# Second attention: which engine multiplies the probabilities by the reciprocal of their sum

## The diff under test

In the second attention (`gated`) the reciprocal of head n no longer releases GpSimd. VectorE waits for its own reciprocal to be written, multiplies the two blocks of probabilities itself and then releases TensorE; GpSimd's `normalise` is called in the first attention only. The number format, the buffers and the order of everything else stay as they were.

```diff
                 def inverse(n):
                     dve.wait_ge(exp_done, n + 1)
-                    dve.reciprocal(rinv[:, n % 4, :], rsum[:, n % 4, :]).then_inc(rinv_ready, 1)
+                    m = dve.reciprocal(rinv[:, n % 4, :], rsum[:, n % 4, :])
+                    if not gated:
+                        m.then_inc(rinv_ready, 1)
+                        return
+                    v = vown.up(m)
+                    dve.wait_ge(vown.sem, v)
+                    for i, (c0, c1) in enumerate(((0, P), (P, 3 * P))):
+                        m = dve.tensor_scalar(prob[:, n % NPROB, c0:c1], prob[:, n % NPROB, c0:c1],
+                                              rinv[:, n % 4, i:i + 1], None, ALU.mult)
+                    m.then_inc(prob_ready, 1)
...
                 for n in range(NH + LAG + 6):
-                    if 1 <= n < NH + 1:
+                    if not gated and 1 <= n < NH + 1:
                         normalise(n - 1)
                     for b, k in steps_at(n):
                         rope(b, k)
```

## The computation

```python
def _L1_attn_ref(x, w_qkv, w_o, q_norm_w, q_norm_b, k_norm_w, k_norm_b):
    H, KV, D = (16, 4, 128)
    ...
    q = _layernorm(q, q_norm_w, q_norm_b)
    k = _layernorm(k, k_norm_w, k_norm_b)
    ...
    q = _rope(q, cos, sin)
    k = _rope(k, cos, sin)
    ...
    scores = jnp.einsum('bhqd,bhkd->bhqk', q, k) / math.sqrt(D)
    causal = jnp.tril(jnp.ones((S, S), bool))
    scores = jnp.where(causal[None, None], scores, -jnp.inf)
    attn = jax.nn.softmax(scores, axis=-1)
    out = jnp.einsum('bhqk,bhkd->bhqd', attn, v)
    out = out.transpose(0, 2, 1, 3).reshape(B, S, H * D)
    out = out * jax.nn.sigmoid(gate)
    return out @ w_o.T
```

## Where the time went without the edit

| | |
|---|---|
| time, median of 3 runs | 1165.59 us (1159.96 to 1167.67) |
| profiled execution, its own time | 1167.82 us |
| its span | 1166.0 us |
| PE busy | 1054.8 us (90%) |
| DVE busy | 708.3 us (61%) |
| ACT busy | 528.2 us (45%) |
| POOL busy | 503.7 us (43%) |
| L709 on POOL, the multiplication of the probabilities, both attentions | 256 instructions, 109.5 us |

### Its profile

One profiled execution on the slowest core, in us unless ns is written; L12 is line 12 of the kernel. 1 busy time (PEld: TensorE's weight loads), 2 busy tenths in 40 slices (PEclk: granted clock), 3 DMA queues, 4 the chain that ended last, 5 costly groups with the idle time before them and its releaser, 6 DMA issues. The chain is left out here.

```text
span 1166.0 us, 16764 instructions
## 1 busy us (share of the span) xinstructions
PE 1054.8 (90%) x5404; PEld 821.6 (70%) x5404; DVE 708.3 (61%) x1575; ACT 528.2 (45%) x1372; POOL 503.7 (43%) x588
## 2 busy tenths in 40 slices
PE   7789999999799997898999996868998998988995
PEld 3468888888554443676777774657886887877784
DVE  2587585845468873576787556755267267284434
ACT  3235555556357663222222333564464464554324
POOL 1445343534211001246777773759178177194000
PEclk9999999999869997999999998989999999999998
DMA  7000000000300000566332102000000002000001
GB/s 249 1 1 1 2 1 1 1 1 2 102 2 1 2 1 18 144 206 179 95 103 65 55 19 73 1 1 1 1 1 2 1 1 109 1 3 1 1 1 37
DMA packets 37455, 43.24 MB, mean 37 GB/s; under 512 B 20373, under 2 KB 31574, under 8 KB 36728
## 3 DMA queue, kind: packets, MB, share of 16 engines
q1 hardware_dynamic: 37368, 42.16, 12.2%
HBM read 40.98 MB, written 1.18 MB: 36 GB/s over the span
## 5 line engine op out<-in xcount | busy, mean ns | idle before, releaser
L709 POOL TENSOR_SCALAR L_prob<-L_prob,L_rinv 128x128 f32<-128x128 f32 (+1 forms) x256 | 109.5, 441 | 180.7 <-DVE L_rinv L604 179.7
L462 ACT ACTIVATE L_prob<-psum,L_nmx 128x128 f32<-128x128 f32 (+1 forms) x256 | 105.0, 419 | 33.2 <-DVE L_nmx L600 33.0
L278 PE MATMUL psum<-w_hi,L_xh 128*128 128x512 f32 x192 | 90.5, 471 | 19.1 <-DVE L_xl L527 11.9
L1105 ACT ACTIVATE M_silu<-psum 128x512 f32<-128x512 f32 x52 | 31.1, 598 | 161.7 <-PE psum L1076 161.7
L1124 POOL TENSOR_TENSOR M_silu_w<-M_silu,M_spread 128x512 f32<-128x512 f32 x48 | 65.5, 1365 | 69.8 <-issue 31.2
L704 POOL TENSOR_TENSOR L_q_rot<-L_t_cos,L_t_sin 128x512 f32<-128x512 f32 x40 | 51.2, 1279 | 97.8 <-DVEq L576 97.8
L502 ACT ACTIVATE L_probT<-psum 128x384 f32<-128x384 f32 x128 | 62.4, 488 | 53.5 <-PE psum L340 51.3
L940 ACT ACTIVATE X_probT<-psum 128x512 f32<-128x512 f32 x128 | 68.0, 603 | 38.9 <-PE psum L903 38.5
L954 DVE TENSOR_REDUCE X_mx<-psum 128x4 f32<-128x1024 f32 x64 | 75.9, 1218 | 12.8 <-PE psum L899 12.7
L350 PE MATMUL psum<-L_probT,L_V 128*128 128x256 f32 x256 | 78.2, 388 | 2.6 <-DVE L_outT L662 2.6
L278 PE MATMUL psum<-w_lo,L_xh 128*128 128x512 f32 x192 | 78.7, 410 | 0.0
(11 more groups left out here) (317 smaller groups left out, 2887.6 us busy)
## 6 DMA issues: line engine op xcount, KB each, us to landing
M_spread<-comb_rows SPq DMA_DIRECT2D x16, 384.0 KB, 3.8
wA<-in_L_attn_w_qkv SPq DMA_DIRECT2D x4, 1280.0 KB, 12.0
M_spread<-comb_rows SPq DMA_DIRECT2D x16, 256.0 KB, 5.4
raw_g<-in_L_ffn_wg SPq DMA_DIRECT2D x16, 192.0 KB, 3.4
raw_u<-in_L_ffn_wu SPq DMA_DIRECT2D x16, 192.0 KB, 3.7
raw_d<-in_L_ffn_wd SPq DMA_DIRECT2D x8, 384.0 KB, 5.5
ffn_raw<-in_L_ffn_W SPq DMA_DIRECT2D x3, 1024.0 KB, 7.6
wA<-in_L_attn_Wq SPq DMA_DIRECT2D x4, 512.0 KB, 8.2
```

The lines of the kernel that those rows point to most:

```text
L278: m = pe.matmul(b_proj[u % 2][:, :], x[:, kc, i * P:(i + 1) * P], ww, start=(kc == 0 and z == 0), stop=(kc == KC - 1 and z == 2))
L462: m = act.activation(prob[:, n % NPROB, c0:c1], b_score[n % 2][:, c0:c1], ACT.Exp, bias=nmx[:, n % 4, i:i + 1], scale=-1.0, accum_out=rsum ...
L709: m = pool.tensor_scalar(prob[:, n % NPROB, c0:c1], prob[:, n % NPROB, c0:c1], rinv[:, n % 4, i:i + 1], 1.0, ALU.mult, ALU.mult)
```

## Measured

About level: a run takes 0.41% more time than it did.

The change makes the kernel slightly slower: 1168.97 us in the median (20 runs, 1162.47 to 1173.06) against 1163.10 us before (20 runs, 1158.55 to 1168.43). The ratio is 1.0041, with a 95% interval of 1.0024 to 1.0059. 0.41% of 1163.1 us is 4.8 us (the two medians by themselves lie 5.9 us apart); the forecast was 9.4 us over the 1165.59 us it started from.

The account below looks back on a forecast made before the run. TensorE was taken to bound the second attention's heads, losing time only where GpSimd brings rotated queries late. From 1165.59 us, -12 from GpSimd and +21 from VectorE gave +9: 1175 us, range 1158 to 1193.

Parts of the forecast that it names:

- -12 from GpSimd: Second attention: two GpSimd multiplications of 0.84 us a head removed, regaining 9 us of waits and perhaps 3 us of clock.
- +21 on VectorE: Three projecting stretches: VectorE's added wait, multiplications and standing lose 9, 9 and 3 us, the middles of the ranges.
- VectorE's budget in the stretches with layer norms: Second and third stretch: over 12 heads VectorE needs 63 to 71 us where some 55 are available, less a head or two of slack.
- the first batch, put at 3 us: First projecting stretch: VectorE's added work loses 0 to 5 us, 3 in the middle.
- GpSimd's backlog bounds the projecting batches: Projecting stretches: GpSimd's step falls to about 3.8 us, under TensorE's estimated 4.4, so its backlog of late rotated queries goes.
- VectorE's tensor_scalar stands while GpSimd runs: Each projecting head: VectorE's SBUF-to-SBUF multiplications stand 0.5 to 1.2 us, beyond an estimated 0.8 us undisturbed.
- The layer norms of the second and third stretch no longer fit: Second and third stretch: about 10 us more layer norms, VectorE already busy 11.39 of 12 us; 3 to 14 us lost in each.
- The other side, 1154 us: Multiplications fall into GpSimd's gaps at 0.8 us, VectorE keeps up, all 12 us return; faster by over 1% had chance 0.17.

## Review

### Why the direction was right and the size was not

The main cause of the outcome: the change wins 14.4 us by relieving GpSimd and loses 19.2 us on VectorE, by the middles of the intervals 8.4 of them to the added work and 10.8 to standing behind GpSimd. Standing is the time by which a VectorE instruction is longer beside a running GpSimd than undisturbed. These are the steps between four kernels, each timed against the one before the change (ratios times 1163.1 us): with the multiplication left out of the second attention 0.9876; with two row reductions of the same undisturbed length on VectorE in its place 0.9948; with the real multiplications on VectorE, the change, 1.0041. The forecast was -12 from GpSimd and +21 on VectorE, in sum +9; measured were -14.4 and +19.2, in sum +4.8 us (2.8 to 6.9). So the sign, and a time inside the range of 1158 to 1193 us, are right, and the size is half.

The step that failed is VectorE's budget in the stretches with layer norms: that over 12 heads it needs 63 to 71 us where the stretch has some 55, and so loses 3 to 14 us, in the middle 9, in each of two stretches. It needed 51 to 52 us of a stretch of 60, and the loss was 4.2 and 4.9 us. The last batch, which lost 5.0 us, was put at nothing without a reason. That the 21 us still came near 19.2 is luck: the first batch, put at 3 us, lost 8.4, and the last batch's 5 made up for the rest.

The stages of the traces, in us, where the three projecting batches run from the row extrema of head 1 to those of head 48 and the last batch from there to the last output product:

| | before | no multiplication | reductions on VectorE | the change |
|---|---|---|---|---|
| heads 1 to 16, projecting | 75.5 | 68.4 | 71.4 | 76.8 |
| heads 16 to 32, projecting, norms | 84.8 | 80.0 | 81.6 | 84.2 |
| heads 32 to 48, projecting, norms | 84.7 | 79.9 | 81.6 | 84.8 |
| last batch, norms, weights | 55.9 | 56.1 | 60.4 | 60.9 |
| sum | 300.9 | 284.4 | 295.0 | 306.7 |

The differences of the sums, -16.5, +10.6 and +11.7 us, agree with the timed -14.4, +8.4 and +10.8 as well as single executions can: other executions with the same code in these batches put the three projecting batches at 243.0, 243.4 and 245.0 us with GpSimd multiplying, and at 244.4, 245.8 and 249.0 us with VectorE multiplying.

Against the kernel before, the net loss lies at the two ends. Three executions with GpSimd multiplying took 73.6, 74.0 and 75.5 us in heads 1 to 16, three with VectorE multiplying 76.8, 76.8 and 78.3 us. In the two batches with norms between, gain and bill cancel: 84.7 to 84.8 us with GpSimd, 83.5 to 85.4 with VectorE. The last batch lost 5.0 us.

**GpSimd's backlog bounds the projecting batches, and 12 us come back when it is relieved.** Right in mechanism, somewhat small. The prediction had 9 us of waits and 3 us of clock. Without the multiplication TensorE's waits in the three batches fell from 15.3 to 5.4 us, 9.9 less; its granted clock rose from 0.98 to 1.00 of 2.4 GHz, and its busy time for the same products fell from 229.6 to 222.7 us, 6.9 less. The clock was the part put too low. In the change itself the wait for the rotated queries on GpSimd also went from 10.9 us to nothing.

**VectorE's tensor_scalar stands while GpSimd runs.** Right, and by the middles of the intervals it is the larger of the two losses. The 128 multiplications took 285 to 1387 ns, the 128 reductions in their place 285 to 344 ns. The Trainium skill, page "SBUF — State Buffer", section "Who interferes with whom", says why the two differ: VectorE and GpSimd share a pair of SBUF ports as an exclusive lock held for a whole instruction, a tensor_scalar can take it, and a tensor_reduce on trn2 never contends. The trace agrees, with the numbers just given.

The size per head was too large. The prediction expected 0.5 to 1.2 us of standing in each projecting head. In the three batches the multiplications of 47 heads took 23.3 + 19.2 = 42.5 us, and undisturbed ones would take 47 x (0.285 + 0.344) = 29.6 us. So they stood for 12.9 us; even if all of it fell on the 35 heads among them that carry projections, that is 0.37 us a head. GpSimd, relieved, was busy for only 108.7 of the 245.8 us, and half of all multiplications took 344 ns or less.

**Standing costs more than TensorE's waits show.** In the three batches the multiplications stood for 12.9 us, and the change takes 11.2 us more than the kernel with the reductions. TensorE's waits account for 14.6 - 11.2 = 3.4 us of that. The rest is TensorE's own busy time for the same products, 231.1 us against 223.4, at a granted clock of 0.97 against 1.00. The prediction counted the clock on the side of the gain alone. The change gave that part back: the clock of these batches is 0.97 after and was 0.98 before.

**The layer norms of the second and third stretch no longer fit, 3 to 14 us lost in each, 0 to 5 us in the first.** This is the step that failed, though its sum was near. Against the kernel without the multiplication the change lost 8.4 us in the first batch, which has no norms of this kind, and only 4.2 and 4.9 us in the two that have them. VectorE was expected to need 63 to 71 us over the 12 heads that carry projections. Busy time by stretch over these heads, second and third batch (from and to, us, then PE, PEld, DVE, ACT and POOL busy with counts, PEclk, DMA, GB/s), before:

```profile
848.74:909.21 60.47, 56.37 (x309) 46.72 (x308) 42.20 (x98) 33.27 (x108) 46.11 (x54) 0.97 0.01 1
933.49:993.96 60.47, 56.40 (x309) 46.62 (x308) 42.17 (x99) 33.18 (x108) 46.09 (x54) 0.97 0.15 54
```

and after:

```profile
846.24:906.20 59.96, 55.81 (x309) 46.88 (x308) 51.20 (x123) 33.96 (x108) 36.82 (x30) 0.97 0.01 2
930.47:991.01 60.54, 57.04 (x309) 47.80 (x308) 52.11 (x123) 33.78 (x108) 36.71 (x30) 0.94 0.14 53
```

VectorE was busy for 51.2 and 52.1 us, and the stretch had 60. The change added 9.0 and 9.9 us, about 0.8 a head, where the forecast had 1.3 to 2.0 (0.8 of work and 0.5 to 1.2 of standing); and the base was too high, as 12 heads of 3.1 us and 10 us of norms make 47 us where VectorE took 42.2 before. So VectorE has room on average. What TensorE loses there are single bursts: in each of the two batches one wait of 2.5 us for the output of a head, which stands in VectorE's order behind the first half of a norm (890.82 us in the second batch; without the multiplication that wait was 0.6 us).

A smaller part of it is that the prediction added the new work to the norms' old durations, and these contained standing of their own, which shrank when GpSimd had less to do: all instructions of the norms in the three batches took 19.2 us before and 16.1 after. Three groups of them (busy us, mean ns), before:

```profile
L1953 DVE TENSOR_SCALAR X<-L_ln_r,L_gln_mv,L_gln_rs 128x256 f32<-128x256 f32 x4 | 3.6, 938 | 0.0
L1940 DVE TENSOR_SCALAR L_gln_ve<-L_gln_mv 128x2 f32<-128x2 f32 x2 | 2.4, 1186 | 0.1
L646 DVE TENSOR_SCALAR X<-X,gam 128x512 f32<-128x512 f32 x2 | 1.0, 478 | 0.0
```

and after:

```profile
L1962 DVE TENSOR_SCALAR X<-L_ln_r,L_gln_mv,L_gln_rs 128x256 f32<-128x256 f32 x4 | 2.3, 610 | 0.0
L1949 DVE TENSOR_SCALAR L_gln_ve<-L_gln_mv 128x2 f32<-128x2 f32 x2 | 0.3, 170 | 0.1
L655 DVE TENSOR_SCALAR X<-X,gam 128x512 f32<-128x512 f32 x2 | 1.9, 960 | 0.0
```

An addition to two numbers in each row took 1186 ns before and 170 ns after; by the difference nearly all of the 1186 was standing. The three groups together went from 7.0 to 4.5 us, although one of them grew. Why the first batch loses the most was not isolated. Its loss against the kernel without the multiplication, 8.4 us, is 5.0 us more of waits, nearly all for VectorE to read a projection bank, and 3.5 us more of TensorE's busy time at a clock of 0.96 in place of 1.00.

**Nothing was counted for the last batch.** That was the omission. The last batch has no projections, but it has the same two layer norms and prepares the weights of the next stage on VectorE and GpSimd. Relieving GpSimd brings it nothing (56.1 against 55.9 us), so it pays in full: 60.9 us, 5.0 us more than before. With the multiplications of the last batch put back on GpSimd it took 55.8 us again. With the change in the last batch alone it took 62.7 us, and the whole kernel 1.0063 of before. Here the added work weighs more than the standing: with the reductions in place of the multiplications the batch took 60.4 us already, and the 6.1 us for which the multiplications stood in it added 0.5. With two such reductions a head added to VectorE in this batch of the kernel before, GpSimd still multiplying, it took 58.6 us. The place where it hurts, first VectorE and then TensorE in the change:

```profile
1038.38 1.56 DVE L611 TENSOR_SCALAR L_prob<-L_prob,L_rinv 128x128 f32<-128x128 f32 x2
1039.87 1.75 DVE L1751 TENSOR_TENSOR dense_up_l_u<-ffn_raw,dense_up_h_u 128x512 fp32r<-128x512 f32 x1
1041.54 0.47 DVE L655 TENSOR_SCALAR X<-X,gam 128x512 f32<-128x512 f32 x1
1042.05 0.69 DVE L1932 TENSOR_TENSOR L_ln_r<-sim,X 128x512 f32<-128x512 f32 x1
...
1044.46 0.41 DVE L671 SCALAR_TENSOR_TENSOR L_outT<-L_gateT,psum 128x256 f32<-128x256 f32 x1
```

```profile
1045.02 0.67 PE L350 MATMUL psum<-L_probT,L_V 128*128 128x256 f32 x2 [3.43 <-DVE L_outT L671]
```

VectorE works without a gap from 1037.34 to past 1044.87. The output of a head (L671), for which TensorE waits 3.43 us, stands in its order behind a pair of multiplications (1.56 us in place of 0.55), a share of the weights and a norm.

**The other side, 1154 us, if the multiplications cost 0.8 us a head and VectorE kept up.** It did not come, and could not: with the reductions, that is with the added work and none of the standing, the kernel took 0.9948 of before, 6.0 us less in place of 12, as the work alone already costs 8.4 us.

Four things stay open. The steps of 0.72% (work) and 0.93% (standing) are each uncertain by 0.3 to 0.4%, so their order is not settled. Shown is that the work alone does not eat the gain (0.9948, its whole interval below 1); that the standing alone would not is so by the middles only. The split by batch rests on single executions. The last batch alone (1.0063) and the three others alone (1.0022) add up to more than the change (1.0041). Last, where the multiplication is left out or replaced TensorE works on unscaled probabilities, and whether that moves its clock was not tried by itself; in the last batch its busy time was 52.8 us both before and without the multiplication, which speaks against it.

### What to carry to other kernels

Moving work off a full engine had a large gross gain here (14.4 us) and a larger bill on the engine that took it (19.2 us). Where the net is a small difference of two large terms, price both in every stage where the move acts, also in those where the relieved engine was not the limit, since these pay without winning. An elementwise VectorE instruction from SBUF to SBUF beside a busy GpSimd is priced at its measured spread there, not at its undisturbed time, and old instructions of the kind can get cheaper when GpSimd is relieved (the norms here, from 19.2 to 16.1 us). Compare an engine's need over a stretch with its measured busy time there before adding to it: here one head's step, scaled up, gave 47 us where 42.2 were on record. To find the price of each term, leave the work out, then put work in its place whose undisturbed length is equal and which the trace shows unstretched, then the real work.

### What the runs showed of the hardware

A row reduction on VectorE from SBUF was never stretched by GpSimd: all 128 lay between 285 and 344 ns beside a GpSimd that was busy for 107.5 of 234.6 us in the projecting batches. A tensor_scalar on the same data ran up to 1387 ns, with the same shortest time.

More waits of TensorE went with a lower granted clock, but not in step. In the projecting batches 11.2 us of waits, the longest 1.9 us, went with a granted clock of 1.00 of 2.4 GHz; 14.6 us of waits, the longest 2.5 us, with 0.97. In the last batch two stretches of 12 us at 0.86 (part of them at 1.2 GHz), in which TensorE had worked 9.01 and 8.57 us, came in one execution and not in another with nearly the same waits (6.5 and 5.9 us); TensorE's busy time for the same products was 54.5 us in the one and 51.6 in the other. The length of such a stage in a single trace can differ by that much.
